# Moving four weight transfers of a two-layer attention and mixture-of-experts kernel to other points of its order

**Trace summary.** The page is one execution under the profiler, slowest core; times in us unless marked ns, Lnnn a source line. Parts: engine busy times, 40 slices in busy tenths (PEclk is TensorE's granted clock), DMA queues, the critical chain, the costliest instruction groups (busy, mean ns, idle before and its releaser), DMA issues. The chain is left out here.

```text
span 74.0 us, 1983 instructions; the slowest of 8 cores (72.1 to 74.0 us)
## 1 busy us (share of the span) xinstructions
PE 64.1 (87%) x753; PEld 41.4 (56%) x755; DVE 51.2 (69%) x148; ACT 34.9 (47%) x96; POOL 17.4 (23%) x47
## 2 busy tenths in 40 slices
PE   3999949999967975999998999799989999899450
PEld 1333236466536753954745777476669778677130
DVE  4654998837744352588999999958971799487720
ACT  0097034738321959239049489951377407620200
POOL 6154850000000021000058433125230000061420
PEclk9999999999999999999999999999999999999999
DMA  0921769999997850000000000000000000000022
GB/s 2 226 72 32 137 107 202 153 175 171 256 287 283 251 162 11 9 4 0 4 0 0 0 0 0 0 9 0 0 0 4 9 0 0 0 9 0 0 71 71
DMA packets 2457, 5.02 MB, mean 68 GB/s; under 512 B 528, under 2 KB 1424, under 8 KB 2448
## 3 DMA queue, kind: packets, MB, share of 16 engines
q1 hardware_dynamic: 1872, 3.29, 14.5%
q0 software_dynamic: 432, 1.57, 13.4%
q10 hardware_dynamic: 144, 0.04, 0.4%
HBM read 6.21 MB, written 0.26 MB: 87 GB/s over the span
## 5 line engine op out<-in xcount | busy, mean ns | idle before, releaser
L877 PE MATMUL sc<-idle 128*128 128x512 bf16 (+1 forms) x15 | 5.7, 551 | 1.3 <-DVE idle L588 1.3
L641 DVE TENSOR_REDUCE nmax<-sc 128x2 f32<-128x512 f32 x8 | 5.1, 685 | 2.3 <-PE sc L944 2.1
L454 ACT ACTIVATE probs<-sc 128x512 f32<-128x512 f32 x9 | 4.7, 605 | 4.2 <-PE sc L970 4.2
L308 POOL TENSOR_SCALAR veM<-mvM 128x1 f32<-128x1 f32 x2 | 0.4, 188 | 25.5 <-DVE mvM L580 25.5
L961 PE MATMUL sc<-xnP,k_pair 32*128 32x128 f32 x72 | 4.2, 284 | 1.1 <-issue 1.1
L733 DVE TENSOR_REDUCE nmax<-sc 128x4 f32<-128x512 f32 x6 | 3.8, 685 | 1.9 <-PE sc L1100 1.9
L944 PE MATMUL sc<-k_pair,xnP 32*128 32x512 f32 x16 | 4.9, 626 | 0.0
L961 PEld LDWEIGHTS sc<-xnP,k_pair 32*128 32x128 f32 x72 | 3.5, 186 | 2.1 <-issue 1.8
L990 PE MATMUL gen<-probs,val 128*32 128x128 f32 x128 | 4.3, 275 | 0.0
L877 PEld LDWEIGHTS sc<-idle 128*128 128x128 bf16 x15 | 1.8, 131 | 4.5 <-issue 3.0
L990 PEld LDWEIGHTS gen<-probs,val 128*32 128x32 f32 x128 | 3.3, 109 | 1.1 <-issue 1.0
(11 more groups left out here) (186 smaller groups left out, 167.2 us busy)
## 6 DMA issues: line engine op xcount, KB each, us to landing
w<-in_w POOLq DMA_DIRECT2D x3, 512.0 KB, 8.7
qof<-in_qof SPq DMA_DIRECT2D x1, 768.0 KB, 10.4
xc<-in_xc SPq DMA_DIRECT2D x4, 128.0 KB, 3.4
kvw<-in_kvw SPq DMA_DIRECT2D x1, 512.0 KB, 11.3
rows<-in_rows SPq DMA_DIRECT2D x1, 512.0 KB, 5.4
small<-in_small SPq DMA_DIRECT2D x1, 264.0 KB, 2.6
rows<-in_rows SPq DMA_DIRECT2D x1, 256.0 KB, 11.2
out_y<-probs SPq DMA_DIRECT2D x2, 128.0 KB, 1.7
```

Source lines behind the costliest of these rows:

```text
L454: nc.scalar.activation(probs0[b][:, PAIR * g:PAIR * g + PAIR, :, j * 128:(j + 1) * 128], again_banks[b][j][g][:, :].rearrange("n (p i m) - ...
L641: V.tensor_reduce(nmax0[b][:, j, PAIR * g:PAIR * g + PAIR], score_banks[b][j][g][:, :].rearrange("m (p n) -> m p n", p=PAIR), AX.X, ALU.ma ...
L877: mm(out[:, 0:columns], idle[:, 0:128], idle[:, 0:columns], start=True, stop=True)
```

**Old kernel.**

| | before |
|---|---|
| three runs, us | 75.61, 76.08, 81.61 |
| median, us | 76.08 |
| profiled execution, its own time, us | 75.81 |
| its span on the slowest core (core 2), us | 74.0 |
| spans of all cores, us | 72.1, 73.6, 74.0, 73.3, 73.5, 72.9, 73.3, 72.4 |
| PE busy | 64.1 us (87%) |
| DVE busy | 51.2 us (69%) |
| ACT busy | 34.9 us (47%) |
| POOL busy | 17.4 us (23%) |

**Computes.**

```python
# x, ctx: (16, 128, 256)
# 1. attention over channels, 8 heads: no projection
q, k, v = heads(ln(x)), heads(ctx), heads(ctx)
x = x + softmax(q.T @ k / 4) @ v.T
# 2. mixture of 8 experts, top 2 by sigmoid(x @ gate.T) + bias, and a shared expert
t = ln(x)
x = x + sum_e(chosen_e * (silu(s_e*t @ w1[e].T) * (s_e*t @ w3[e].T)) @ w2[e].T) \
      + (silu(t @ sw1.T) * (t @ sw3.T)) @ sw2.T
# 3. attention over tokens, 16 heads of 16
q = rms(ln(x) @ q_w.T + q_b); k = rms(ctx @ k_w.T + k_b); v = ctx @ v_w.T + v_b
x = x + softmax(q @ k.T / 4) @ v @ o_w.T + o_b        # the image keys' part; the text part is empty of keys
# 4. linear layer with a scale for each output channel
x = x + x @ (weight * scale[:, None]).T + bias
```

**Patch.**

`qof` is issued right behind `small` and the expert bias, without its wait for `w1`. `kvw`, and with it the first group of rows and `sw2` behind it in SyncE's list, is issued only when both sums `apply_first` of batch 0 are done (the semaphore `pv0`). `w2` gets the same wait in GpSimd's list, and its place there moves from ahead of `values(1)` to behind it. The second group of rows still waits for `w2`.

```diff
             sp.dma_start(small[:, :, :], io["small"]).then_inc(small_in, 16)
             sp.dma_start(ebias[:, :], io["e_b"].to_broadcast([128, E])).then_inc(small_in, 16)
-            sp.wait_ge(w1_cast, 16)
             sp.dma_start(qof[:, :, :, :], io["qof"]).then_inc(qof_in, 16)
+            sp.wait_ge(pv0, nth(pv0, 0))
             sp.dma_start(kvw[:, :, :], io["kvw"]).then_inc(kv_in, 16)
             load_rows(K_B, Q_B, kv_rows_in)
             sp.dma_start(sw2[:, :], io["sw2"]).then_inc(small_in, 16)
...
             def load_cast(w, name, done):
 
-                pool.wait_ge(ctx_loaded[1], 16)
+                if name == "w2":
+                    pool.wait_ge(pv0, nth(pv0, 0))
+                else:
+                    pool.wait_ge(ctx_loaded[1], 16)
                 pool.dma_start(w[:, :, :, :] if name != "w2" else w[:, :, :], io[name]).then_inc(done, 16)
...
             rsqrt('P', 1)
             load_cast(w3, 'w3', w3_cast)
+            values(1)
             load_cast(w2, 'w2', w2_cast)
-            values(1)
             rsqrt('M', 0)
```

**Predicted.** From 6 to 34 us, alternation of TensorE, ScalarE and VectorE in the first attention was taken as the bound, not weight arrival. Transfers 0, 75.81 minus 0.4 gives 75.4 us, between 74.4 and 76.5 us in 8 of 10 cases.

**Effect.** The edit cost 5.7% of the run time.

| | before | after |
|---|---|---|
| median, us | 76.1 | 80.22 (79.81 to 80.78) |
| ratio of after to before | | 1.057, 95% interval 1.047 to 1.066 |
| profiled execution, us | 75.81 | 80.31 |
| its slowest core, us | 74.0 | 78.5 |
| granted clock of TensorE, by core | 0.988 to 1.000 | 0.942 to 0.977 |

The change made the kernel 5.7% slower. All ratios here are of fast executions alone, which leaves out the one of 81.61 us of the kernel before, so they differ a little from the quotient of the medians. Code behind the change stands three lines lower in the kernel after: L870 is L873 there, L990 is L993.

What follows compares the result with a forecast made beforehand.

Steps and rivals of the forecast that it cites:

- the held key and value weights: Key and value weights, first used at 34.22 us: issued at 20.3 us, they land at 31.6 us, 2.6 us before use.
- no transfer enters the path: Held transfers, from 20.3 us: all land before their uses, so they add a term of 0.
- TensorE's stop at 21 to 23 us: Core 2, before the second pass of scores: most of a 1.10 us stop may go; gain held to 0.3 to 0.5 us.
- the strongest way to a slower time: Burst at 20.3 us: 1.3 us stop on every core, 0.5 us lateness, 77.6 us; chance 0.07 for over 2% slower.

**Why the prediction was wrong.**

The forecast was 75.4 us, little changed; the kernel took 80.22 us against 76.1 us, 5.7% more. Step by step:

- That the held key and value weights, issued at 20.3 us, land at 31.6 us and so ahead of their use: right, and with more room: issued at 20.97 us on core 2, they took 4.7 us and were in at 25.7 us.
- That no transfer enters the path, a term of 0, since the shared weight `sw2` behind them has a later use still: this step failed. The order of first reads was taken for the order of first waits. The gate matmul of batch 0 does not read `sw2`, but it waits for 48 counts of a semaphore to which `small`, the expert bias and `sw2` each give 16. The hold put `sw2`, by its place in SyncE's list, behind the key and value weights. It landed at 31.5 us on core 2, and TensorE stood for it 1.5 to 2.9 us on every core.
- That TensorE's stop at 21 to 23 us may go: right on the core for which it was read: its stop of 1.10 us went and the mean of the query weights started 0.93 us earlier. On other cores it was between 0.7 us earlier and 0.7 us later, so it was no gain for the slowest core in general. The loss behind it was far larger. The forecast took this stop for late instructions, and the times in the trace support that: in the kernel before, the block of instructions that core 2 fetched at that time took 1.8 us and was in at 21.5 us, on the other cores by 21.1 us at the latest, and TensorE went on 1.2 us after it.
- That the strongest way to a slower time is a burst from 20.3 us on that falls on the next late instructions or holds the second group of bias rows, at 77.6 us, with a chance of 0.07 for a kernel slower by over 2%. The burst was real and got far too small a chance. In the changed kernel it struck first through `sw2`, which this rival does not name; its late instructions showed as stops once that wait was gone. The bias rows did no harm: they were issued at 31.18 us and no step waited for them. The price was too low as well: the term that was left out is the clock. After the wait at the gate the granted clock stood at 0.5 for about 6 us, and the same steps took 6.91 us where they had taken 4.01 us, 2.9 us more on core 2.

The main cause of the slower time is that the third expert weight, `w2`, and the key and value weights with all that follows them were released by the same event (the end of batch 0's first sums) and shared the DMA engines at 21 to 31 us. That brought `sw2` in late, at which the gate matmul stood for up to 2.9 us, and the clock was halved behind it. Four kernels show the first link as a table of two holds (the query weights, issued early, go with the hold of SyncE's list; "not held" in the changed row has `w2` issued at 10 to 11 us instead of about 9 us):

| ratio to before | w2 not held | w2 held to the end of batch 0's sums |
|---|---|---|
| SyncE's list as before | 1 | 0.985 |
| SyncE's list as changed | 1.006 | 1.057 |

Neither hold costs more than 0.6% alone. Together they cost 5.7%, and if `w2` is held still longer, until the others have landed, the kernel takes 75.59 us, a ratio of 0.994. So it is the overlap and not the lateness of `w2`, nor that of the second bias rows, which were issued at 36.05 us there. From 24 to 30 us on core 2 of the changed kernel the 16 engines were busy but moved only 140 GB/s by the profile's count, and 72% of their time was the software queue's, which carries `w2`. The count has `w2` by its 2 bytes an element in SBUF, and in HBM it has 4 (over the whole execution the page counts 5.02 MB moved and 6.21 MB read from HBM):

```profile
DMA packets 278, 0.84 MB, mean 140 GB/s; under 512 B 15, under 2 KB 15, under 8 KB 278
## 3 DMA queue, kind: packets, MB, share of 16 engines
q0 software_dynamic: 122, 0.50, 72.0%
q1 hardware_dynamic: 156, 0.34, 26.2%
```

The Trainium skill, "DMA: Bandwidth & Descriptors", section "Issuing engines are not separate DMA queues", states that transfers of all issuing engines interleave on the same 16 DMA engines. The trace agrees: on core 2, `sw2` from SyncE took 9.7 us from issue to landing beside `w2` from GpSimd, and 5.8 us with `w2` not held.

The overlap reaches TensorE by two ways, and removing one is not enough. One is the gate's wait for `sw2`. With `sw2` on its own semaphore that wait was gone, and the kernel still took 78.74 us; with `sw2` issued early it took 78.86 us. The other way is TensorE's own instructions. With `sw2` on its own semaphore, four cores stopped for 1.4 to 2.5 us with no wait that the profile shows, and just these had the transfer of a block of instructions (queue q8) start at 28.7 us or later; the other four had it start by 26.8 us and no stop. With ten idle matmuls (products of zeros that nobody reads) put into the wait, even an idle matmul, which needs no data of any transfer, stopped for 1.73 us on a core where that block started at 29.9 us. In these two kernels and the one with `sw2` issued early, twelve cores had such a stop, of 0.28 us or more, and on all twelve TensorE went on 1.26 to 1.53 us after the block was in. With `w2` not held, or held till the others had landed, the block started by 27.8 us on every core, and no stop at that place is over 0.16 us. No run moved the instruction block alone, so that it causes the stop is well supported and not isolated.

In the changed kernel itself the second way was mostly not in force: the block started at 21.1 to 26.9 us on cores 0, 2, 3, 4 and 6, and at 28.1 us on core 7. On cores 1 and 5 it started at 29.5 and 30.3 us; with the same lag of 1.3 to 1.5 us TensorE would have stood behind the gate till about 31.8 and 32.6 us (an estimate), almost as long as it stood for `sw2`, till 32.2 and 32.8 us. The Trainium skill, "Runtime: NRT & Kernel Launch", section "Instruction fetch mechanics", states that a sequencer fetches its next block by a DMA queue of its own, and calls the cost of a new block mostly hidden. The first part agrees with queue q8 in the trace. The second does not hold on the cores with late blocks, if it is the block that TensorE stood for there for up to 2.5 us.

Behind the wait comes the clock: it fell on all eight cores of the changed kernel. The ten idle matmuls in the wait kept it at 0.985 to 1.000 on all cores, and the ratio fell from 1.057 to 1.040, though the wait for `sw2` stayed. Behind the stops it fell on some cores only. With `sw2` on its own semaphore, two cores had the same stop of 1.37 us: the one that kept its clock spans 75.3 us, the one that lost it 76.6 us.

**What to carry to other kernels.**

- For each transfer that is moved, list the waits on its semaphore and not only the readers of its tile; a count shared by several transfers is met by the last of them, and every transfer behind a hold in the same list is held too.
- Two holds released by one event make a burst: try each alone and try them one behind the other. Here one hold alone won 1.5%, and the pair lost 5.7%.
- Price a stop of TensorE with the half clock behind it: here 1.4 us of delay at the gate brought 2.9 us more on core 2. It is a chance and not a certainty: a core that stood for 2.20 us kept its clock. When one wait is removed and the time stays, look for the next row marked issue at the same place.

**What the runs showed of the hardware.**

- The length of one stop did not settle whether the clock fell. When `sw2` was issued early, the clock fell to 0.64 from 30 to 31 us and to 0.50 behind it on core 4, after a stop of TensorE of 0.44 us; on core 3 of the same run, with a stop of 0.82 us, it stayed at 1.00. With `sw2` on its own semaphore it stayed at 1.00 on a core behind a stop of 2.20 us and fell on another behind one of 1.37 us.
- In one execution with `sw2` on its own semaphore, an instruction block of 0.02 MB started at 24.64 us on the core where the queue of `w2` had 34% of the DMA engines' time from 20 to 28 us, and at 29.74 us on the core where it had 51%.
- TensorE went on 1.26 to 1.53 us after a late block of instructions was in, on all twelve cores of three kernels that stopped at the step behind the gate or at an idle matmul ahead of it.
- With most of the DMA engines' time in the transfer that converts to bfloat16, 140 GB/s were counted from 24 to 30 us, against 286 GB/s from 20 to 24 us of the kernel before, where 85% of the engines' time was in plain transfers. The count takes the converted bytes: with 4 bytes read for each 2 counted, the first figure is some 223 GB/s read (an estimate: twice 0.50 MB and 0.34 MB in 6 us).
